# GpSimd's order within a slot: normalising first, the addition of the mean one slot later, gathers in seven slots

## The edit

GpSimd calls `normalise` at the start of a slot instead of at its end; `finish` works on the unit of the slot before (`BACK + 1`); the 24 gathers of a group are issued in seven slots (2, 4, 4, 4, 4, 4, 2) instead of eight of three. The stores stand a slot later in the sync queue (`BACK + 2`), and the list of slots is one longer.

```diff
--- before.py
+++ after.py
@@ -266,13 +266,13 @@
         TAPS, SUM, GELU, IMP_OUT, FLAT = (10, 17, 25, 31), (15, 23, 28, 33), 34, 36, 38
         SEARCH, IMP_IN = 40, 58
         MASKS, SCANS, RANKS, HOT, PICK, INDEX = 65, 66, 68, 70, 72, 72
-        GATHER, GATHERS = 74, (3, 3, 3, 3, 3, 3, 3, 3)
+        GATHER, GATHERS = 74, (2, 4, 4, 4, 4, 4, 2)
         REST, SPLIT, PARTS_OUT = 75, (83, 84, 85), 88
         EMBED, PROJECT, SCORES = 82, 86, 87
         MIX, NORM, FEED, NORM2 = SCORES + 26, SCORES + 27, SCORES + 30, SCORES + 33
         SCATTER, BACK = SCORES + 35, SCORES + 41
         IMPB = (BACK - 3, BACK + 1, BACK + 9, BACK + 16)
-        SLOTS = range(INTO, U * G + BACK + 1)
+        SLOTS = range(INTO, U * G + BACK + 2)
 
 
         TWO_BANKS = next(g for g in range(G + 1) if U * g + BACK > U * (G - 1) + INTO + U - 1)
@@ -477,7 +477,7 @@
                 for b in range(NB):
                     for g, n in at(s, TAPS[b]):
                         taps_in(g, b)
-                for g, n in at(s, BACK + 1, U):
+                for g, n in at(s, BACK + 2, U):
                     for o in range(12):
                         if (10 * o + 9) // 4 == n:
                             out_store(g, o)
@@ -1038,7 +1038,10 @@
                 if s == 27:
                     pool.wait_ge(dve_set, upto(dve_set, 0, 2))
                     gp.tensor_tensor(bn[:, 7:8], bn[:, 7:8], eps_col[0:H, 0:1], ALU.pow).then_inc(bn_rstd, 1)
-                for g, n in at(s, BACK, U):
+                for part in range(3):
+                    for g, b, n in images(s, NORMAL[part]):
+                        normalise(g, b, part)
+                for g, n in at(s, BACK + 1, U):
                     finish(g, n)
                 for k, first in enumerate((PROJECT, PROJECT, PROJECT + 1, PROJECT + 2)):
                     for g, n in at(s, first):
@@ -1058,9 +1061,6 @@
                 for k in range(3):
                     for g, n in at(s, SPLIT[k]):
                         split(g, k)
-                for part in range(3):
-                    for g, b, n in images(s, NORMAL[part]):
-                        normalise(g, b, part)
 
 
         @block.vector
```

## What the kernel has to compute

```python
xn = gn(x)                                        # per image and channel
imp = sigmoid(gelu(bn(conv7x7_dil5(xn))))
idx = sort(top_k(imp.reshape(B, -1), 192))
tokens = (xn * imp)[idx] + pos[idx]
t1 = layernorm(tokens + attention(tokens) @ w_o.T + b_o)          # gain, shift
t2 = layernorm(t1 + relu(t1 @ w1.T + b1) @ w2.T + b2)             # gain, shift
out = x + (xn * imp).at[idx].set(t2)
```

## The kernel as it stood

| | us |
|---|---|
| median of 3 runs (1381.52 to 1384.39) | 1383.65 |
| the profiled execution's own time | 1389.83 |
| its span in the trace | 1386.8 |
| TensorE (PE) busy in the span | 997.1 |
| VectorE (DVE) busy | 907.4 |
| GpSimd (POOL) busy | 680.9 |
| ScalarE (ACT) busy | 665.9 |

### Profiler output for the unedited kernel

The page is one execution under the profiler, slowest core; times in us unless marked ns, Lnnn a source line. Parts: engine busy times, 40 slices in busy tenths (PEclk is TensorE's granted clock), DMA queues, the critical chain, the costliest instruction groups (busy, mean ns, idle before and its releaser), DMA issues. The chain is left out here.

```text
span 1386.8 us, 21567 instructions
## 1 busy us (share of the span) xinstructions
PE 997.1 (72%) x6440; PEld 764.6 (55%) x6440; DVE 907.4 (65%) x2483; ACT 665.9 (48%) x1466; POOL 680.9 (49%) x949
## 2 busy tenths in 40 slices
PE   1497866598578886897788779976776675676646
PEld 1365544376456765775577557764554564455424
DVE  8145787478377867886788678866785675344523
ACT  1244342165345644764476446642653355356423
POOL 1132224531564267636863676367517455752453
PEclk9699998799799988999999989997987599599855
DMA  9498976466355978797979777854454444426658
GB/s 196 132 269 230 247 211 174 120 160 157 80 155 116 262 184 215 193 277 190 234 191 277 192 201 205 236 161 122 98 168 107 117 123 127 127 64 200 167 168 267
DMA packets 181222, 246.86 MB, mean 178 GB/s; under 512 B 70741, under 2 KB 77141, under 8 KB 181109
## 3 DMA queue, kind: packets, MB, share of 16 engines
q1 hardware_dynamic: 170613, 238.46, 63.7%
q10 hardware_dynamic: 2304, 4.65, 1.6%
q0 software_dynamic: 8192, 2.40, 1.2%
HBM read 123.61 MB, written 121.80 MB: 177 GB/s over the span
## 5 line engine op out<-in xcount | busy, mean ns | idle before, releaser
L1018 POOL TENSOR_SCALAR res<-res,mom 128x440 f32<-128x440 f32 (+1 forms) x256 | 157.7, 618 | 357.7 <-DVE res L1314 351.9
L534 PE MATMUL cv<-X,w_conv 128*128 128x330 f32 (+1 forms) x1024 | 311.2, 430 | 26.2 <-ACT cvr L828 14.8
L871 ACT ACTIVATE pr<-sc,least 128x192 f32<-128x192 f32 x384 | 140.9, 420 | 239.7 <-DVE least L1278 185.6
L842 ACT ACTIVATE wgt<-ib,eps_col,mom 128x440 f32<-128x440 f32 (+1 forms) x256 | 176.6, 697 | 140.2 <-PE ib L581 126.0
L534 PEld LDWEIGHTS cv<-X,w_conv 128*128 128x128 f32 x1024 | 193.8, 206 | 64.5 <-ACT cvr L828 25.7
L814 ACT COPY xt<-xb 110x512 f32<-110x512 f32 x225 | 132.8, 590 | 166.7 <-PE xb L518 96.3
L518 PE MATMUL xb<-cst,X 128*110 128x128 f32 x900 | 152.9, 296 | 79.1 <-ACT xt L814 47.3
L1314 DVE SCALAR_TENSOR_TENSOR res<-tr,mom,wgt 128x440 f32<-128x440 f32 (+1 forms) x192 | 122.5, 644 | 129.4 <-PE tr L568 90.4
L666 PE MATMUL pp<-cst,pr 128*96 128x128 f32 x768 | 127.0, 291 | 96.2 <-ACT pr L871 50.4
L653 PE MATMUL sc<-k_b,qm 128*128 128x192 f32 x768 | 170.6, 347 | 19.8 <-ACT k_b L859 7.6
L518 PEld LDWEIGHTS xb<-cst,X 128*110 128x110 f32 x900 | 104.9, 143 | 107.6 <-ACT xt L814 53.3
(11 more groups left out here) (173 smaller groups left out, 1484.0 us busy)
## 6 DMA issues: line engine op xcount, KB each, us to landing
table<-xt SPq DMA_DIRECT2D x240, 224.0 KB
rt<-table SPq DMA_DIRECT2D x240, 224.0 KB
out<-res SPq DMA_DIRECT2D x320, 137.5 KB
X<-in_x SPq DMA_DIRECT2D x58, 412.5 KB, 5.7
X<-in_x SPq DMA_DIRECT2D x58, 343.8 KB, 5.4
conv_rows<-cvr SPq DMA_DIRECT2D x64, 188.0 KB
y<-conv_rows SPq DMA_DIRECT2D x64, 165.4 KB
out<-res SPq DMA_DIRECT2D x64, 68.8 KB
```

Of the source, the lines that this page charges most:

```text
L534: last = mm(cv[:, 0:CUT[half]], w_conv[:, 4 * q + z], X[:, m % XI, at0:at0 + CUT[half]], start=z == 0, stop=z == 3)
L842: last = A(wgt[:, n % 2, at0:at0 + w], ib[:, at0:at0 + w], ACT.Identity, scale=mom[:, NB * g + b, 2:3], bias=eps_col[:, 1:2])
L871: last = A(pr[:, unit % 2, 2 * m + t, :], sc[:, k % 2, K * t:K * t + K], ACT.Exp, scale=-1.0, bias=least[:, k % 2, t:t + 1])
L1018: last = gp.tensor_scalar(v, v, 1.0, mom[:, NB * g + b, 0:1], ALU.mult, ALU.add)
```

## A guess before measuring

The prediction took the exchange between TensorE, VectorE and ScalarE to bound the steady part, not GpSimd. Gains of 1.4 + 1.4 + 1.5 = 4.3 us took 1383.65 to 1379.4 us, range 1371 to 1387.

## On the chip

The edit cost 1.8% of the run time.

| | before | after |
|---|---|---|
| median of ten runs each, us | 1385.79 | 1412.86 |
| lowest to highest, us | 1381.52 to 1395.04 | 1406.95 to 1416.75 |
| span of the profiled execution, us | 1386.8 | 1405.3 |
| VectorE (DVE) busy, us | 907.4 | 918.7 |
| GpSimd (POOL) busy, us | 680.9 | 681.8 |

The changed kernel is slower: the ratio is 1.0181, with a 95% interval of 1.015 to 1.0211.

What follows compares the result with a forecast made beforehand.

Steps and rivals of the forecast that it cites:

- Where the change acts, GpSimd does not bound the kernel: Steady part: GpSimd idles 351.9 us before its additions, TensorE waits only 7.0 us for it, so other engines set the time.
- The gathers in seven slots: Gather slots of a group: the sum 1.4 + 1.4 + 1.5 counts nothing for packing four gathers to a slot.
- The strongest way to the other side: Gather slots: 5.6 us of GpSimd work in some 4.7 us delays normalising, giving 1391.5 us; slower had chance 0.16.
- The drain: After the last group: GpSimd's power starts sooner in both layer normalisations, without its addition ahead, gaining 1.4 us each.
- 1.5 us from the masked queries: TensorE's 7.0 us of waits for GpSimd's masked queries, spread over the groups, may shrink; 1.5 us counted.
- The rest of the order: GpSimd's slots: the addition no longer holds later work to VectorE's unit; most idle time moves elsewhere; later stores count nothing.

## Afterwards

### Why the prediction was wrong

The prediction was 1379.4 us, faster by 4.3; measured were 1412.86 us against 1385.79, slower by 27. The main cause is the packing of the gathers, four to a slot in five slots: with that line alone put into the kernel before, it took 1412.08 us (ratio 1.022), and with that line alone taken out of the change, 1382.02 us (ratio 0.9982, not to be told from 1). A slot is one pass of the loop over `SLOTS`; units are the slots of a group's last stage, and the gathers of a later group lie in units 6 to 12 (before the change 6 to 13).

- **Where the change acts, GpSimd does not bound the kernel.** This is the step that failed. It was read from two waits, 351.9 us in which GpSimd waits for VectorE and 7.0 us in which TensorE waits for GpSimd, both over the whole span. Between the first and the last gather of a group GpSimd waits little: summed over groups 2 to 5, it waited for VectorE for 13.6 of 164.7 us before the change, and for 3.1 of 149.2 us after. With eight gathers a group left out, the changed kernel took 1328.71 us, 84 us less or 1.3 us for each gather, where a gather takes GpSimd 1.23 us. Little of the cost shows as a wait for GpSimd: while it issues gathers, TensorE's results reach the engines that wait for them late, on average 1.05 us before and 2.55 us after, and these waits carry no name. How the cost divides between GpSimd's time and this lateness was not separated.
- **The gathers in seven slots have no term in the sum.** They were taken as the same 24 instructions in another place, which costs nothing if GpSimd does not bound the kernel. Four of them with an addition take 5.6 us, in slots that took 4.5 us on average (units 6 to 15 before). With the packing alone, units 6 to 15 became 27.8 us longer over six groups, 4.6 us a group; the two slots of two gathers and the one of none did not give back what the five full ones lost.
- **The strongest way to the other side had the right place and the wrong way.** It reckoned that GpSimd falls 4.5 us a group behind, let a quarter of that through, and by a late normalising; 1391.5 us came of it. With the packing alone all of it came through (the 4.6 us above), but TensorE waited only 0.4 us for the normalising in the changed kernel. That way exists all the same: with one more GpSimd instruction (a power on 96x8 elements, 1.67 us) behind the gathers in four slots of the kernel before, the convolution waited 67.7 us for the normalising, and the kernel took 1406.01 us.
- **The drain gains 1.4 us at each of two normalisations.** Right in mechanism and near in size: the power of the last group's first layer normalisation begins 0.09 us after VectorE's last instruction instead of 1.38 us, that of the second 0.08 instead of 1.32 us. The last sixty units took 4.7 us less after the change, and 4.9 us less with the order changed and the gathers left at three a slot.
- **1.5 us from the masked queries.** TensorE's wait for them fell from 7.0 to 3.0 us; what of it reached the end can't be told apart.
- **The rest of the order costs nothing.** With gathers of three and the rest of the change kept, the kernel took 1382.02 us against 1384.43, and the 4.3 us forecast lie within the interval of the measured ratio (0.9955 to 1.0009, so 6 us faster to 1 us slower). That is luck in part: units 6 to 15 took 7.7 us more, units 22 to 29 11.0 us more and units 16 to 21 15.4 us less, a balance of which the sum had nothing. Not foreseen either were the collisions of the normalising with VectorE, which was busy 11.3 us longer after the change. Taking them away left the time at 1411.83 us, so they lay off the path.

### What to carry to other kernels

Do not read an engine's slack from its idle time over the whole span: take the slots in which its work is densest, and ask there what a removed instruction is worth. Indirect DMAs that GpSimd issues were dear here, beside a TensorE that is in a tight loop with other engines: 1.3 us each. Their packing counted, and not only their number, so spread them evenly over as many slots as what hangs behind them allows; here ten slots were too many, as the tokens came late (1394.01 us, ratio 1.0104). An even split can be worth more than one slot less, since what a full slot loses, an emptier one need not give back.

### What the runs showed of the hardware

- While GpSimd issued the gathers of groups 2 to 5 in the changed kernel, TensorE's results came up to 9 us later than the modelled ends, while VectorE's and ScalarE's semaphores stayed at 0.01 us; several groups of matmuls then showed their updates within 0.1 us of one another. Over the nine kernels the mean went from 0.16 us at 0.50 gathers per us to 2.55 us at 0.64. The rate alone does not fix it: at 0.52 and 0.53 it was 0.59 us with ten slots and 0.13 us with a power behind the gathers.
- A 128x1100 normalising on GpSimd (1.27 us) stretched a VectorE instruction of 110x440 elements beside it from 0.62 to 2.19 us.
